# AdaLN block with path attention and FP4 feed-forward on 8 cores: shorter tail of the first attention, halved turns, split rounding and later keys in the second

## Chip, cores and metric

One Trainium2 chip, all 8 of its NeuronCores, one launch, no collectives. Two cores work on each of the 4 batches. The metric is device time in microseconds of the slowest core.

## The reference

Two layers run one after the other on x of shape (4, 512, 128). Each is an attention and a feed-forward part with adaptive layer norm: six modulation rows come from `silu(c) @ wmod`; a part computes `x + gate * f(norm(x) * (1 + scale) + shift)`, and a gate is pushed away from zero to at least 0.25 in size.

- Layer 0, attention: "path" attention, 16 heads of 8 repeated twice to 32. The logits are corrected by a triangular solve over directions w (a delta-rule product of Householder-like steps), then causal softmax, values and an output projection of 256 to 128.
- Layer 1, attention: plain full attention, 16 heads of 64 with biases, no mask.
- Both feed-forward parts: gate, up and down projection (128 to 352 and back) with silu. Activations and weights are rounded to FP4 blockwise: 16 elements share `max|x|/6`, and each element goes to the nearest of 0, 0.5, 1, 1.5, 2, 3, 4, 6.

All arithmetic is float32.

## The kernel before

The program is written by hand per engine, in blocks that end with a barrier of all engines: `start` (modulation, tables, first norm and projections), `sweep` (the triangular part inside chunks of 8 tokens), `path_attention`, `project_out0`, `feed_forward` 0, `full_attention`, `feed_forward` 1, `store`. The order of work on each engine is the order of the code; waits are on counting semaphores. Both cores of a batch compute layer 0 whole; in layer 1 the queries, the feed-forward part and the output are one half of the tokens for each (`own_half`).

**Tail of `path_attention`.** 128 steps (64 chunks of 8 tokens, 2 groups of 16 heads) go through scores, maximum (VectorE), exponentials with row sums (ScalarE), turns by TensorE (`turn`, L870), copies by VectorE (`copy_turned`, L796) and values (`values`, L887). At the end `invert_sums(r)` takes the reciprocal of a group's 64 columns of sums (L978) and spreads it onto a diagonal of 128x512 (L982); `spread_sums(r)` (L897) brings it to the layout of the outputs by a matmul; `extract` (L965, L969) gates and sums the last outputs; `divide(r)` (L987) makes `keep["att"]`. Group 0 goes through all of it first: one tile `rdiag` serves both groups, and VectorE does all but the matmuls. GpSimd's last work there is the gates' arithmetic (L831 to L835).

**`project_out0`.** Eight matmuls (each two records) into one bank, one signal, then gate and residual of 128x512 on VectorE (L1032, L1035). TensorE ends with two calls of the filler `stay_awake` (L1043), a matmul of 128x512 whose result nobody reads.

**`full_attention`.** 8 pairs of heads (`PAIRS`), two tiles of 128 own queries each (`OT`), so M=16 loop steps of 2 heads x 128 queries x 512 keys.
- Projections, n = 0 to 7: TensorE makes one eighth of the values (L1261, 512 columns), the keys of pair n (L1265, 512 columns) and the queries of pair n (L1271, 256 columns). VectorE evacuates values (L1399) and queries (L1401), ScalarE keys with their bias (L1348). The loop waits for all queries, keys and values.
- Loop, n = 0 to 19, on TensorE: `scores(n)` (L1279; two matmuls with 64 rows of contraction each, one per head, into two banks), `values` of one half of a pair at n = 2p+3 and 2p+4 (L1301; the second half also turns the widened reciprocals, L1310), `turn(n-1)` (L1289; 4 transposes of 128x128 for each head).
- VectorE in a step: maximum (L1416), reciprocal of sums at even n (L1420), copy of head 0's turned exponentials (L1410), one rounding step of the weights, scaling of a pair's output (L1429).
- ScalarE in a step: two exponentials with row sums (L1365), copy of head 1's turned exponentials (L1356), copy of the spread reciprocals (L1374).
- GpSimd: one widening copy per pair (L1384).
- `round_weights` rounds layer 1's weights in 27 steps of VectorE, one per step of the code, in three rounds of 9 (gate, up, down weights) that all share five scratch tiles; each waits for the one before by `weights_rounded`. Layer 0's weights were rounded in `path_attention` by `split_round`, in 30 steps, on VectorE and GpSimd in turn.

## Time and profile before

| | us |
|---|---|
| median of 3 runs (lowest, highest) | 412.69 (412.32, 414.67) |
| the profiled execution | 415.08 |
| its span, slowest core (core 6) | 413.3 |
| spans of the other cores | 407.2 to 412.2 |
| TensorE busy in the span | 356.3 (86%) |
| VectorE busy | 323.6 (78%) |
| ScalarE busy | 193.6 (47%) |
| GpSimd busy | 162.4 (39%) |

The profile is of one execution, on its slowest core; times in rows are from the start of the span. The stages follow each other at about 43 (sweep), 107 (path attention), 263.3 (output projection), 267.3 (feed-forward), 299.7 (second attention) and 389.3 us (feed-forward). The granted clock is the share of TensorE's 2.4 GHz that it was given; 0.50 is 1.2 GHz. A busy share says what an engine did, not what it was waited for. In rows, PE is TensorE, PEld its weight loads, DVE VectorE, ACT ScalarE and POOL GpSimd; "issue" and "PEq" are time in which nothing the profile shows was waited for.

### The profile page before, as it was taken

How to read it: one execution, taken by the hardware profiler on the slowest of the kernel's cores; microseconds unless marked ns; L12 is line 12 of the kernel's file. 1: busy time of each engine (PE TensorE's matmuls, PEld its weight loads, DVE VectorE, ACT ScalarE, POOL GpSimd, SP SyncE). 2: the span in 40 equal slices, each digit the busy share in tenths (PEclk: the TensorE clock that was granted, in tenths of full speed). 3: DMA queues.
4: the chain of work that ended last, by engine and by line, in shares of the span. 5: the costliest groups of instructions: out<-in, count | busy, mean ns of one | idle time of the engine just before them, and what ended most of it. 6: DMA issues, size and time to landing. Idle time of an engine off the chain costs nothing. (4 is left out here: it accounts for less than half of the span.)

```text
span 413.3 us, 8022 instructions; the slowest of 8 cores (407.2 to 413.3 us)
## 1 busy us (share of the span) xinstructions
PE 356.3 (86%) x2862; PEld 200.2 (48%) x2862; DVE 323.6 (78%) x762; ACT 193.6 (47%) x563; POOL 162.4 (39%) x197
## 2 busy tenths in 40 slices
PE   2595886778999899999999999878889989998875
PEld 1232454443666556655565555434535445555533
DVE  4587499999877889988887789688666767867594
ACT  1277100104577678878876773022113566564130
POOL 5994256762879778765351470010010000000000
PEclk9999599999856899999999999989989999999999
DMA  6940000000000000000000000000000000000000
GB/s 153 275 157 0 3 0 0 0 2 0 2 3 2 2 2 2 3 3 2 3 2 2 2 2 2 2 1 0 0 0 2 0 0 2 0 2 2 0 0 13
DMA packets 3754, 6.69 MB, mean 16 GB/s; under 512 B 1611, under 2 KB 2635, under 8 KB 3499
## 3 DMA queue, kind: packets, MB, share of 16 engines
q1 hardware_dynamic: 3603, 5.92, 4.9%
q0 software_dynamic: 112, 0.26, 0.4%
q8 instruction: 23, 0.38, 0.4%
q14 instruction: 16, 0.13, 0.1%
HBM read 6.05 MB, written 0.13 MB: 15 GB/s over the span
## 5 line engine op out<-in xcount | busy, mean ns | idle before, releaser
L860 PE MATMUL path_s<-keep_z,path_bdq 64*64 64x32 f32 (+59 forms) x480 | 75.2, 431 | 2.1 <-ACT keep_prob L937 2.1
L852 PE MATMUL path_z<-keep_z,path_bdh 64*64 64x32 f32 (+58 forms) x472 | 70.4, 424 | 0.0
L796 DVE COPY keep_probT<-path_t 128x128 f32<-128x128 f32 (+3 forms) x128 | 56.4, 481 | 14.7 <-PE path_t L870 14.7
L937 ACT ACTIVATE keep_prob<-path_s,path_nmax 128x8 f32<-128x8 f32 (+42 forms) x128 | 60.9, 478 | 11.9 <-DVE path_nmax L959 11.0
L959 DVE TENSOR_REDUCE path_nmax<-path_s 128x1 f32<-128x8 f32 (+42 forms) x128 | 54.8, 428 | 4.4
L925 ACT COPY keep_z<-path_z 128x8 f32<-128x8 f32 (+61 forms) x124 | 43.8, 369 | 23.4 <-PE path_z L852 20.9
L870 PE MATMUL path_t<-keep_ident,keep_prob 128*128 128x128 f32 x320 | 52.8, 297 | 0.7 <-DVE keep_probT L796 0.7
L870 PEld LDWEIGHTS path_t<-keep_ident,keep_prob 128*128 128x128 f32 x320 | 35.3, 147 | 24.3 <-issue 13.9
L678 PE MATMUL sweep_v<-keep_probT,keep_same 128*128 128x512 f32 (+7 forms) x64 | 28.9, 580 | 13.5 <-DVE keep_probT L593 13.4
L852 PEld LDWEIGHTS path_z<-keep_z,path_bdh 64*64 64x64 f32 x472 | 29.5, 151 | 22.8 <-issue 15.0
L547 POOL TENSOR_TENSOR path_bdh<-keep_seen,keep_same 128x256 f32<-128x256 f32 x30 | 25.7, 855 | 28.6 <-PE path_s L860 28.3
L1384 POOL COPY att_wide<-att_rinv 128x256 f32<-128x256 f32 x8 | 3.2, 400 | 73.9 <-DVE att_rinv L1420 73.9
L860 PEld LDWEIGHTS path_s<-keep_z,path_bdq 64*64 64x64 f32 x480 | 29.1, 150 | 4.2 <-ACT keep_prob L937 3.0
L1365 ACT ACTIVATE att_prob<-att_s,att_nmax 128x512 f32<-128x512 f32 x32 | 21.7, 683 | 19.8 <-DVE att_nmax L1416 19.8
L627 ACT ACTIVATE keep_lg<-sweep_l,sweep_masked 128x64 f32<-128x64 f32 x16 | 4.7, 374 | 48.6 <-PE sweep_l L695 48.6
L547 POOL TENSOR_TENSOR path_bdq<-keep_seen,keep_same 128x256 f32<-128x256 f32 x30 | 26.2, 872 | 0.0
L656 POOL TENSOR_TENSOR sweep_kprod<-keep_moved,keep_w 128x64 f32<-128x64 f32 (+6 forms) x14 | 18.7, 1336 | 16.7 <-DVE keep_moved L615 16.6
L937 ACT ACTIVATION_READ_ACCUMULATOR keep_prob<-path_s,path_nmax 128x1 f32 x128 | 25.2, 197 | 0.0
L887 PE MATMUL path_o<-keep_probT,keep_v 128*32 128x128 f32 (+3 forms) x640 | 24.5, 287 | 0.3 <-DVE keep_probT L796 0.3
L957 DVE COPY path_s<-keep_lg 128x8 f32<-128x8 f32 x128 | 20.6, 161 | 3.8 <-PE path_s L860 2.0
L1416 DVE TENSOR_REDUCE att_nmax<-att_s 128x2 f32<-128x1024 f32 x16 | 19.5, 1221 | 4.3 <-PE att_s L1279 4.2
L678 PEld LDWEIGHTS sweep_v<-keep_probT,keep_same 128*128 128x128 f32 x64 | 11.4, 215 | 22.8 <-DVE keep_probT L593 17.4
(262 smaller groups left out, 679.2 us busy)
## 6 DMA issues: line engine op xcount, KB each, us to landing
keep_wqkvT<-in_wqkvT SPq DMA_DIRECT2D x1, 1536.0 KB
keep_wg<-in_wg SPq DMA_DIRECT2D x1, 704.0 KB
start_qkvb<-in_qkvb SPq DMA_DIRECT2D x1, 512.0 KB, 7.2
keep_b_v<-in_b_v SPq DMA_DIRECT2D x1, 512.0 KB
keep_woT<-in_woT SPq DMA_DIRECT2D x1, 512.0 KB
start_wmod<-in_wmod SPq DMA_DIRECT2D x2, 192.0 KB, 6.2
start_wmod<-in_wmod SPq DMA_DIRECT2D x1, 384.0 KB, 5.9
keep_wd<-in_wd SPq DMA_DIRECT2D x1, 352.0 KB
```

The lines of the kernel that those rows point to most:

```text
L547: return eng.tensor_tensor(dst[:].rearrange("p c (h d) -> p c h d", d=HD), src[:, :, k * BCH:(k + 1) * BCH].rearrange("p d c -> p c d").un ...
L678: ins = nc.tensor.matmul(ps_v[g][:, lo:c0 + BANK, :].rearrange("p c n -> p (c n)"), keep["same"][:], prod[g][:, lo:c0 + BANK, :].rearrange ...
L796: nc.vector.tensor_copy(probT[r][kb % 2][:, 0:j, i % BCH, :], ps_t[n % 2][:, 0:j * P].rearrange("p (j f) -> p j f", f=P))\
L852: ins = nc.tensor.matmul(ps_z[n % 2][rows, 0:C * i], block_h(r, i // BCH)[rows, i % BCH, :], now[rows, :], start=True, stop=True)
L860: ins = nc.tensor.matmul(ps_s[n % 3][rows, 0:C * i], block_q(r, i // BCH)[heads, i % BCH, :], now[heads, :], start=True, stop=True)
L870: ins = nc.tensor.transpose(ps_t[n % 2][:, j * P:(j + 1) * P], prob[r][i % BCH][:, j * P:(j + 1) * P], keep["ident"][:])
L887: ins = nc.tensor.matmul(ps_o[q0:q0 + QH * HD, (r * OCH + at) * QH * C:(r * OCH + at + BCH) * QH * C] .rearrange("p (c f) -> p c f", c=BCH ...
L925: nc.scalar.copy(z[r][(i + 1) % 2][:, 0:C * i], ps_z[n % 2][:, 0:C * i]).then_inc(z_copied, 1)
L937: nc.scalar.activation(prob[r][i % BCH][:, 0:size(i)], ps_s[n % 3][:, 0:size(i)], ACT.Exp, bias=nmax[:, col:col + 1], accum_out=rsum[:, co ...
L957: nc.vector.tensor_copy(ps_s[n % 3][:, C * i:size(i)], lg[r][:, C * i:size(i)]).then_inc(own_in, 1)
L959: nc.vector.tensor_reduce(nmax[:, col:col + 1], ps_s[n % 3][:, 0:size(i)], AX_X, ALU.max, negate=True).then_inc(max_done, 1)
L1365: nc.scalar.activation(prob[n % 2][k][:], ps_s[n % 2][:, k, :], ACT.Exp, bias=nmax[:, n, k:k + 1], accum_out=rsum[:, n, k:k + 1]).then_inc ...
```

## The change

1. `path_attention`: the tail leaves the loop. VectorE inverts the sums of both groups in one instruction and makes group 1's diagonal, GpSimd makes group 0's; TensorE spreads group 1, then group 0, then two fillers; the divisions follow in that order.
2. `project_out0`: two banks, two signals, VectorE works in halves of 128x256.
3. `full_attention`, rounding: `round_weights` goes; `split_round` takes the layer and does its 10 steps per round here too: steps 0 to 3 and 5 of a round by VectorE at listed places, 4 and 6 to 9 by GpSimd, listed ahead of its widening copies.
4. `full_attention`, turns: 16 transposes of 64 rows x 128 columns, the upper and the lower 64 query rows into different banks; VectorE copies the bank of the first half of the queries of both heads, ScalarE the other; one signal `t_done` per turn.
5. `full_attention`, order: VectorE rounds and scales ahead of its copy of turned exponentials; ScalarE copies the spread reciprocals at the start of a step.
6. `full_attention`, keys: pairs 4 to 7 are projected at n = 6, 8, 10, 12 of the loop, into the banks of the outputs, with the bias on ScalarE behind the exponentials.

```diff
-                def invert_sums(r):
-                    cols = slice(r * NCH, (r + 1) * NCH)
-                    vec.wait_ge(exp_done, pos[r, NCH - 1] + 1)
-                    nc.vector.reciprocal(rinv[:, cols], rsum[:, cols]).then_inc(rinv_ready, 1)
...
+                def invert_sums():
+                    vec.wait_ge(exp_done, S)
+                    nc.vector.reciprocal(rinv[:], rsum[:]).then_inc(rinv_ready, 1)
+                    vec.wait_ge(rinv_ready, 1)
+                    nc.vector.tensor_tensor(rdiag[1][:], last(rinv[:, NCH:2 * NCH], C), middle(keep["diag8"][:], NCH), ALU.mult)\
+                         .then_inc(rd_ready, 1)
+                pool.wait_ge(rinv_ready, 1)
+                nc.gpsimd.tensor_tensor(rdiag[0][:], last(rinv[:, 0:NCH], C), middle(keep["diag8"][:], NCH), ALU.mult)\
+                    .then_inc(first_rd_ready, 1)
+                spread_sums(1)
+                spread_sums(0)
+                stay_awake(nc, keep, ps_s[0], 2)
+                invert_sums()
+                extract(LAST_OWN)
+                divide(1)
+                divide(0)
...
+        EARLY = PAIRS // 2
+        late_keys_at = {2 * n - 2: n for n in range(EARLY, PAIRS)}
+        first_steps = lambda k: tuple(SPLIT_STEPS * k + step for step in range(4))
+        vector_rounds_at = {0: first_steps(0), 2: (5,), 6: first_steps(1), 7: (SPLIT_STEPS + 5,),
+                            PAIRS + 3: first_steps(2), PAIRS + 5: (2 * SPLIT_STEPS + 5,)}
+        pool_rounds_before = {0: (4, 6, 7, 8, 9, 14, 16, 17, 18, 19), 1: (24,), 2: (26, 27, 28, 29)}
...
+                def project_keys(n):
+                    if n >= EARLY:
+                        pe.wait_ge(oT_ready, n - EARLY + 1)
+                    if n >= 2:
+                        pe.wait_ge(k_read, n - 1)
+                    nc.tensor.matmul(ps_o[n % 2][:], keep["wqkvT"][:, 1, n * P:(n + 1) * P], hT[:], start=True, stop=True)\
+                        .then_inc(k_done, 1)
...
                 def scores(n):
                     p, i = divmod(n, OT)
+                    pe.wait_ge(k_read, max(p + 1, EARLY))
...
-                        if n:
-                            pe.wait_ge(t_copied[k], n)
+                        if n and k == 0:
+                            pe.wait_ge(t_copied[0], n)
+                            pe.wait_ge(t_copied[1], n)
                         for j in range(TT):
-                            ins = nc.tensor.transpose(ps_t[k][:, j * P:(j + 1) * P], prob[n % 2][k][:, j * P:(j + 1) * P],
-                                                      keep["ident"][:])
-                        ins.then_inc(t_done[k], 1)
+                            for a in range(2):
+                                rows, at = slice(a * HALF, (a + 1) * HALF), (k * TT + j) * HALF
+                                ins = nc.tensor.transpose(ps_t[a][:, at:at + HALF], prob[n % 2][k][rows, j * P:(j + 1) * P],
+                                                          keep["ident"][rows, rows])
+                    ins.then_inc(t_done, 1)
...
                 for n in range(END):
                     if n < M:
                         scores(n)
                     if n in (0, 1):
                         stay_awake(nc, keep, ps_o[0], 1)
+                    if n in late_keys_at:
+                        project_keys(late_keys_at[n])
                     if n in values_at:
                         values(*values_at[n])
...
                 for n in range(END):
+                    if n in scale_at:
+                        p = scale_at[n]
+                        act.wait_ge(spread_done, p + 1)
...
+                        nc.scalar.copy(spread[p % 2][:], ps_o[p % 2][:, OT * P:]).then_inc(spread_copied, 1)
                     if n < M:
                         act.wait_ge(max_done, n + 1)
...
+                    if n in late_keys_at:
+                        keep_keys(late_keys_at[n])
+                    if 1 <= n < M + 1:
+                        copy_turned(n - 1)
...
                 for p in range(PAIRS):
+                    for n in pool_rounds_before.get(p, ()):
+                        split_round(nc.gpsimd, keep, 1, n, rounding, weights_rounded)
                     pool.wait_ge(rinv_ready, p + 1)
...
-                    if 1 <= n < M + 1:
-                        copy_turned(n - 1)
-                    if PAIRS + n < WEIGHT_STEPS:
-                        round_weights(nc.vector, vec, keep, 1, PAIRS + n, rounding, weights_rounded)
+                    for step_no in vector_rounds_at.get(PAIRS + n, ()):
+                        split_round(nc.vector, keep, 1, step_no, rounding, weights_rounded)
                     if n in scale_at:
...
                         nc.vector.tensor_tensor(oT[:, p, :], ps_o[p % 2][:, 0:OT * P], spread[p % 2][:], ALU.mult).then_inc(oT_ready, 1)
+                    if 1 <= n < M + 1:
+                        copy_turned(n - 1)
```

## Rows read from the trace of the kernel before

**Rows 1.** Windows, middle of the second attention's loop: us, busy (count) per engine, granted clock, DMA.
```profile
344.90:372.30 27.40, 25.76 (x170) 14.37 (x168) 20.12 (x34) 16.58 (x44) 1.60 (x4) 1.00 0.01 2
```
**Rows 2.** Timeline, tail of path attention: start us, us, engine, line, op, names [idle before].
```profile
256.21 0.54 DVE L978 RECIPROCAL path_rinv<-path_rsum 128x64 f32<-128x64 f32 x1
...
257.85 0.69 DVE L965 TENSOR_TENSOR path_own<-path_o,keep_own 128x512 f32<-128x512 f32 x1 [0.38 <-PE path_o L887]
...
258.58 1.05 DVE L969 TENSOR_REDUCE path_oT<-path_own 128x128 f32<-128x512 f32 x1
...
259.66 0.55 DVE L978 RECIPROCAL path_rinv<-path_rsum 128x64 f32<-128x64 f32 x1
...
262.16 0.69 DVE L987 TENSOR_TENSOR keep_att<-path_oT,path_z 128x512 f32<-128x512 f32 x1 [0.62 <-PE path_z L897]
...
263.28 2.02 PE L1024 MATMUL out_psy<-keep_o_wT,keep_att 128*128 128x128 f32 x16 [0.30 <-PEq L799]
```
**Rows 3.** Timeline, a reciprocal of 128 columns (VectorE) and a product of 128x512 (GpSimd).
```profile
39.62 0.95 DVE L531 RECIPROCAL start_squares<-start_squares 128x128 f32<-128x128 f32 x1
...
209.18 1.04 POOL L808 TENSOR_TENSOR path_own_pool<-path_own_raw,keep_own 128x512 f32<-128x512 f32 x1 [3.98 <-ACT path_own_raw L945]
```
**Rows 4.** Timeline, TensorE at the end of the output projection.
```profile
265.14 1.88 PE L1043 MATMUL out_idle<-keep_wqkvT,keep_ident 128*128 128x512 f32 x4
```
**Rows 5.** Timeline and a window of `att_scale` (VectorE's busy us) in the projections.
```profile
309.33 0.67 DVE L90 TENSOR_REDUCE att_amax<-keep_wg 88x32 f32<-88x512 f32 x1
309.00:316.00 7.00, 0.51 (x2) 0.97 0.01 2
313.14 0.41 PEld L1261 LDWEIGHTS att_t<-keep_wqkvT,att_hT 128*128 128x128 f32 x2
313.56 0.48 DVE L1401 TENSOR_SCALAR att_qT<-att_s,keep_b_qk 128x256 f32<-128x256 f32 x1 [0.60 <-PE att_s L1271]
315.29 0.41 PEld L1261 LDWEIGHTS att_t<-keep_wqkvT,att_hT 128*128 128x128 f32 x2
...
324.84 1.13 PE L1279 MATMUL att_s<-att_kT,att_qT 64*128 64x512 f32 x4 [0.58 <-DVE att_qT L1401]
```
**Rows 6.** Timeline of GpSimd, first and last of four rounding steps of layer 0's weights.
```profile
126.91 1.93 POOL L159 TENSOR_SCALAR path_grid<-path_grid 88x512 f32<-88x512 f32 x1
...
131.62 1.05 POOL L165 TENSOR_TENSOR keep_wg<-path_xn,path_scale 88x512 f32<-88x512 f32 x1
```
**Rows 7.** Feed-forward of layer 0: TensorE's timeline on core 6; window of core 7.
```profile
274.77 0.41 PE L1075 MATMUL ffn_psx<-keep_ident,ffn_h 128*128 128x128 f32 x2 [2.20 <-DVE ffn_h L108]
272.00:278.00 6.00, 3.95 (x9) 2.38 (x10) 5.31 (x16) 2.12 (x3) 0.00 (x0) 0.72 0.00 0
```
**Rows 8.** Timeline, one pair of heads in the second attention's loop.
```profile
361.16 0.58 ACT L1356 COPY att_probT<-att_t 128x512 f32<-128x512 f32 x1
...
361.84 1.08 PE L1301 MATMUL att_o<-att_probT,att_v 128*64 128x256 f32 x8 [0.50 <-issue]
...
362.85 1.09 PE L1289 MATMUL att_t<-keep_ident,att_prob 128*128 128x128 f32 x8
...
363.88 1.13 PE L1279 MATMUL att_s<-att_kT,att_qT 64*128 64x512 f32 x4
...
364.95 0.42 DVE L1429 TENSOR_TENSOR att_oT<-att_o,att_spread 128x256 f32<-128x256 f32 x1 [0.62 <-ACT att_spread L1374]
365.29 1.21 DVE L1416 TENSOR_REDUCE att_nmax<-att_s 128x2 f32<-128x1024 f32 x1
...
367.88 0.58 ACT L1356 COPY att_probT<-att_t 128x512 f32<-128x512 f32 x1
```
**Rows 9.** Timeline, weight loads: 88-column matmuls at full clock, quarter rows at half clock.
```profile
389.25 0.66 PEld L1112 LDWEIGHTS ffn_psm<-keep_ident,keep_wg 88*128 88x128 f32 x8 [1.46 <-issue]
40.63 0.94 PEld L432 LDWEIGHTS start_four<-start_squares,start_expand 32*128 32x128 f32 x16 [1.70 <-DVE start_squares L531]
```
**Rows 10.** Groups of ScalarE, 43 to 108 us (sweep): busy us, mean ns.
```profile
L627 ACT ACTIVATE keep_lg<-sweep_l,sweep_masked 128x64 f32<-128x64 f32 x16 | 4.7, 374 | 48.6 <-PE sweep_l L695 48.6
L632 ACT ACT_TABLE_LOAD x1 | 1.3, 1283 | 5.6 <-PEq L290 5.6
```

More of the change, by code:

```diff
@@ L117, in rounding_tiles, with split_round @@
     return [m.sb(n, [P, nb]) for n in ("amax", "scale", "inv")] + [m.sb(n, [P, nb, BLK]) for n in ("xn", "grid")]
-WEIGHT_STEPS = 3 * QUANT_STEPS
-def round_weights(dve, vec, keep, layer, n, tiles, rounded):
-    k = n // QUANT_STEPS
+SPLIT_STEPS = 10
+def split_round(eng, keep, layer, n, tiles, rounded):
+    k, step = divmod(n, SPLIT_STEPS)
     rows, src = (FR, keep["wg"][:, layer, k, :, :].rearrange("p r d -> p (r d)")) if k < 2 else (P, keep["wd"][:, layer, :])
-    blocks = src.shape[1] // BLK
-    src = src.rearrange("p (n c) -> p n c", c=BLK)
-    if n:
-        vec.wait_ge(rounded, n)
-    quantise_step(dve, n % QUANT_STEPS, src, src, *(t[0:rows, 0:blocks] for t in tiles)).then_inc(rounded, 1)
-SPLIT_STEPS = 10
-def split_round(eng, keep, n, tiles, rounded):
-    k, step = divmod(n, SPLIT_STEPS)
-    rows, src = (FR, keep["wg"][:, 0, k, :, :].rearrange("p r d -> p (r d)")) if k < 2 else (P, keep["wd"][:, 0, :])
     blocks = src.shape[1] // BLK
@@ L737, in path_attention @@
         nmax, rsum, rinv = (m.sb(n, [P, NG * NCH]) for n in ("nmax", "rsum", "rinv"))
-        rdiag = m.sb("rdiag", [P, NCH, C])
+        rdiag = [m.sb(f"rdiag{r}", [P, NCH, C]) for r in range(NG)]
         ps_s = [m.ps(f"s{r}", [P, 512]) for r in range(3)]
@@ L765, in path_attention @@
         extract_at = {pos[NG - 1, ob * OCH + OCH - 1] + LT + 2: ob for ob in range(NCH // OCH)}
-        group_end = {r: pos[r, NCH - 1] + LT + 2 for r in range(NG)}
-        END = group_end[NG - 1] + 4
+        LOOP_END = pos[NG - 1, NCH - 1] + LT + 3
+        END = LOOP_END
         vector_rounds_at = {NG * (BCH + 3 * BCH * k + d): SPLIT_STEPS * k + step
@@ L907, in _ @@
                             values(*values_at[n])
-                        for r in range(NG):
-                            if n == group_end[r] + 1:
-                                spread_sums(r)
-                                stay_awake(nc, keep, ps_s[0], 2 - r)
                     for n in both:
@@ L1001, in _ @@
                         if n in vector_rounds_at:
-                            split_round(nc.vector, keep, vector_rounds_at[n], rounding, weights_rounded)
-                        if extract_at.get(n) == LAST_OWN:
-                            extract(LAST_OWN)
-                        for r in range(NG):
-                            if n == group_end[r]:
-                                invert_sums(r)
-                            if n == group_end[r] + 3:
-                                divide(r)
+                            split_round(nc.vector, keep, 0, vector_rounds_at[n], rounding, weights_rounded)
+                invert_sums()
+                extract(LAST_OWN)
+                divide(1)
+                divide(0)
 def project_out0(nc, keep):
@@ L1016, in project_out0 @@
         y = m.sb("y", [P, TT, D])
-        ps_y, ps_idle = m.ps("psy", [P, 512]), m.ps("idle", [P, 512])
+        ps_y, ps_idle = [m.ps(f"psy{k}", [P, 512]) for k in range(2)], m.ps("idle", [P, 512])
         y_done, y_gated, x_done = (m.sem(n) for n in ("y_done", "y_gated", "x_done"))
@@ L1233, in full_attention @@
         prob = [[m.sb(f"prob{b}{k}", [P, T]) for k in range(2)] for b in range(2)]
-        probT = [[m.sb(f"probT{b}{k}", [P, TT, OT, P]) for k in range(2)] for b in range(2)]
+        probT_both = [m.sb(f"probT{b}", [P, 2, TT, OT, P]) for b in range(2)]
+        probT = [[probT_both[b][:, k] for k in range(2)] for b in range(2)]
         oT = m.sb("oT", [P, PAIRS, OT * P])
@@ L1345, in _, with keep_keys @@
                 nc.scalar.copy(hT[:], ps_t[0][:]).then_inc(hT_ready, 1)
-                for n in range(PAIRS):
+                def keep_keys(n):
                     act.wait_ge(k_done, n + 1)
@@ L1374, in _ @@
                         nc.scalar.copy(spread[p % 2][:], ps_o[p % 2][:, OT * P:]).then_inc(spread_copied, 1)
+                    if n < M:
+                        act.wait_ge(max_done, n + 1)
+                        for k in range(2):
+                            if n >= 2:
+                                act.wait_ge(t_done, n - 1)
+                            nc.scalar.activation(prob[n % 2][k][:], ps_s[n % 2][:, k, :], ACT.Exp, bias=nmax[:, n, k:k + 1],
+                                                 accum_out=rsum[:, n, k:k + 1]).then_inc(exp_done, 1)
+                    if n in late_keys_at:
+                        keep_keys(late_keys_at[n])
+                    if 1 <= n < M + 1:
+                        copy_turned(n - 1)
             @block.gpsimd
```

67 lines of the change are left out of this document (30 added, 37 removed).

## The prediction

> **What bounds the kernel now.** Two views, in this order. The windows by stage come first: in the middle of the second attention's loop TensorE is busy for 25.76 of 27.40 us, GpSimd for 1.60 [rows 1]. The reader should see that TensorE is nearly full and GpSimd nearly free. Then the timeline of each stretch tells which wait ends last.
>
> In the tail the last matmuls of the values are behind by 257.8, and a row of VectorE steps follows: a reciprocal at 256.21, the gate of the last outputs at 257.85, its sum, a second reciprocal at 259.66 and the second division at 262.16; the output stage begins at 263.28 [rows 2]. VectorE bounds it.
>
> The projections go at TensorE's pace: 2.15 us per step (313.14 to 315.29), in which 512+512+256 columns pass without a gap [rows 5].
>
> In the loop one pair of heads takes 6.72 us from a copy of ScalarE to the same copy one pair later (361.16 to 367.88) [rows 8]. The chain in it: copy 0.65, values 1.04 (361.81 to 362.85), turn 1.03 (to 363.88), scores 1.07 (to 364.95), a scaling of VectorE that stands ahead of the maximum, so that this starts at 365.29, 1.22 for the maximum, some 1.37 for the exponentials. Every second pair is 6.98, 6.85 on average. Each of TensorE's blocks holds 0.86 us of columns and 0.17 to 0.2 around them.
>
> **The change part by part.**
>
> *Tail.* Now one reciprocal over 128 columns, which costs 0.95 [rows 3] from 256.25 to 257.2; VectorE's diagonal (128x512 like the gate, 0.69 [rows 2]) to 257.95 while GpSimd makes the other in about 1.04 (its product of 128x512 [rows 3]), to 258.4, its queue being empty. Both matmuls go from 258.0 to 259.85. The gate (0.69) and the sum (1.05) [rows 2] end at 259.85, the divisions (0.69 each) at 261.3. TensorE's two fillers (0.86 each) end at 261.7. Before, the second division ended at 262.85 and the stage at 263.28 less 0.3; now 262.0 for the start of the next. **-1.3**; bounds -1.6 (fillers hidden) and -0.6 (GpSimd's product at twice its row).
>
> *Output projection.* Two halves let VectorE finish 0.5 earlier, but TensorE's fillers end the stage (265.14 to 267.02 [rows 4]), and they are unchanged. **0**; bounds -0.5 and +0.2.
>
> *Projections.* Four key matmuls of 0.86 leave: steps 4 to 7 cost TensorE 1.29 each, so it would be done some 3.4 us sooner, near 320.5. VectorE is not: the rounding is a serial chain over two engines. GpSimd's steps 6 to 9 take 5.8 us (126.91 to 132.68 [rows 6]), and they start when VectorE has done its step 5 behind the queries of n=2, which are read at 313.56 for 0.48 [rows 5]: the step takes some 0.41 more, to 314.5, and GpSimd ends at 320.4. (Step 4, GpSimd's at about 311 to 312, is done by then.) At n=6 VectorE waits for them ahead of its step 10, with the last values and queries queued behind it. Then four steps: 0.67 for the reduction, 0.51 for the scale and the reciprocal together [rows 5], a fourth on 32 columns that I take as 0.18, and gaps, 1.55 in all. Then the last values (0.69, as the gate) and queries (0.48), and the first scores at 323.25 against 324.84 [rows 5]. **-1.6**; bounds -3.4 (no wait on GpSimd) and -0.4 (GpSimd 20% slower). GpSimd's steps 16 to 19 end at 329.4, ahead of the first use of its widened sums and of step 20. The table of exponentials is loaded once for 1.28 us, before the loop too; in the sweep 16 Identity activations follow such a load without another one [rows 10], so the key biases inside the loop bring none.
>
> *The clock.* TensorE now has nothing between 320.5 and 323.25. The row to read beside it is in the feed-forward stage: after 2.20 us of idleness at 272.6 to 274.8 the granted clock fell, and not on this core alone: between 272 and 278 the mean is 0.72 on core 7, and 0.72 to 0.77 on each of the eight. 0.72 [rows 7] is a mix of 2.4 and 1.2 GHz that costs 0.28x6=1.7 us of TensorE's time if all of it is needed. A gap of 2.75 is longer. Some of the slow stretch falls into waits for VectorE and the two fillers. **+1.1**; bounds 0 (no fall) and +1.7. The Trainium skill, "TensorE: Matmul & The Clock Gate", Part 1, has the array throttled by default and released by activity; the trace agrees, and by that rule the gap that this change opens speaks against it.
>
> *Turning in halves.* A turn was 8 transposes of 128 columns; it is 16 of 64, on the upper and lower 64 rows into two banks. The scores show that two such halves run side by side: four records of 512 columns in 1.07 [rows 8]. Then the columns need 0.43. Weight loads may bind: eight loads of 128 columns each take 0.66 less 0.14 over seven, 0.074 each, with 88-column matmuls; 16 loads into quarter rows took 0.94 at half clock [rows 9], so loads of different rows overlap. Per pair of halves 0.054 to 0.074, per turn 0.43 to 0.59: I take 0.50, 0.36 less than now. Upper bound: sixteen loads one after the other at 0.107, 1.71.
>
> Turn and scores now use the same halves of rows. The projections have no gap between unlike matmuls of one shape [rows 5], so I take off 0.18 more where scores follow a turn; the loop below gains 3.0 with it and 1.9 without, and the whole sum would be -3.7. The Trainium skill, "TensorEngine Tiling (Array Packing)", Key Properties, says that changing the tiling mode drains the engine; no row has turn and scores in one shape. By that rule the drain between them goes, as I take it.
>
> *VectorE's and ScalarE's order.* The scaling goes ahead of the copy, out of the way of the maximum: -0.35 in odd steps.
>
> *Keys in the loop.* Steps 6, 8, 10 and 12 each get a matmul (0.86+0.17) and a bias on ScalarE (0.69 as in the projections) between the exponentials and the copy that the next values wait for: +0.72 on the chain.
>
> *The loop's sum.* Ordinary pair: 6.85-0.54-0.35=5.96, TensorE 5.5. Pair with a key: 5.96+0.72=6.68, TensorE 6.5, so about 6.7, 0.15 less than now. Steps 0 to 2: -0.5. 2 to 4: -0.54, and +0.2 for four rounding steps. 4 to 6: -0.89. Four key pairs: -0.6. The end, two turns with no scores behind: -0.7. **-3.0**; bounds -4.5 and +1.3 (below).
>
> Sum -1.3-1.6+1.1-3.0 = -4.8. The profiled execution took 415.08 us (span 413.3 on the slowest core) and would take 410.3. It stands 2.4 above the median of 412.69, which becomes **407.9**. 0.5%, about what a measurement of this kernel can tell from no change, is 2.1 us.
>
> **The rivals.**
> *The clock holds and GpSimd keeps up.* For it: core clocks after shorter gaps differed. Against: eight of eight fell after 2.20. -1.3-1.6-3.0=-5.9, with the loop at its bound -7.4: 406.8 to 405.
> *The turns gain nothing* (loads bind at the present 0.86). Then the keys are only moved: ordinary pair -0.35, key pair 6.85-0.35+0.72=7.2, +0.35 four times, -0.35 at steps 4 to 6, +0.2 for rounding: loop +1.3. Sum -1.3-1.6+1.1+1.3=-0.5: 412.2. For it: 16 loads where there were 8. Against: [rows 9].
> *Slower:* halves that don't run side by side. Each turn 1.71, +0.85 sixteen times, and 4x1.03 for keys with no slack to take them: loop about +14, sum 412.7+12=425. It decides as soon as a turn costs over 0.03 more than today's 1.03. Against it: the scores' overlap [rows 8] and the quarter rows [rows 9].
> *The change does not do what it says* in one part: the output halves, which I count as 0.
>
> **How the numbers follow.** Forecast 0.67, better 0.12, flat 0.15, slower 0.06. The range reaches from the better case with most of its bounds, 404.2, to 411.3, which takes in the forecast with no gain by shape, the full clock cost and GpSimd's bound, and leaves out the slower case and half of the flat. Faster by over 0.5%: the first two but 0.01, 0.78; within: 0.15; slower: 0.07.
>
> **What would show it.** Right: second division ended and output stage begun 1.3 earlier; VectorE waiting for GpSimd ahead of its second reduction of the weights, TensorE idle 2.5 to 3 us ahead of the first scores and a granted clock of 0.5 behind it; a turn of 0.6 to 0.7 from its start to the scores; pairs of 6.0 without and 6.7 with a key. Wrong: turns of over 0.9, key pairs above 7, a table load in the loop, or projections that end 3 us sooner.

## The result, and the profile after

The changed kernel takes **406.92 us** (median of 4 runs, 405.93 to 407.38); the kernel before took 412.5 beside it (4 runs). The ratio is 0.9852, with a 95% interval of 0.9817 to 0.9887; by the medians alone the gain is 5.6 us, by the ratio 6.1. Now and then a run takes some per cent longer because the cores of one die get a lower clock; ratios leave such runs out. The forecast was 407.9, with a range of 404.2 to 411.3.

The profiled execution took 405.93 us, its span 404.1 on the slowest core, core 3; the other cores took 398.5 to 404.1. It is 9.15 us shorter than the profiled execution before, and 3.6 of these lie in stages that the change doesn't touch: core 3 began its tail that much sooner, at a mean granted clock of 0.98 instead of 0.92 in the sweep (43 to 110 us). So whole spans of single executions can't be set against each other. What can is the length of each stage on each core. This table has it for all eight cores, worked out from the timeline of each core, always from start to start: the tail from the last read of the sums behind an exponential of the path attention to the first output matmul; from there to the first matmul of the values; the projections from there to the first scores; the loop from the first scores to the second attention's own first output matmul. Where two numbers stand, TensorE's granted clock was 1.0 in the stage on the cores of the first, and fell at or just ahead of it on those of the second.

```
                    tail   to 1st values  projections  loop
before              9.1    41.7 to 42.0   18.0 / 19.7  59.1
after               7.8    40.5 to 41.8   16.0 / 17.7  56.2 / 57.8
cores with 2nd, before                    4 of 8       none
cores with 2nd, after                     3 of 8       4 of 8 (the slowest too)
```

So the tail gave 1.3, the stretch to the first values some 0.2 on the seven cores where the clock falls in it (it fell on all eight before), the projections 2.0, the loop 2.9, and a new fall of the clock took 1.7 back on half of the cores. That is -4.7 on a core where it falls and -6.4 on one where it holds.

Behind the loop there is a difference that no part of the change is aimed at. From its end to the issue of the store of the output it is 26.6 us on every core, before and after. But the store lands 2.35 to 2.75 us behind its issue on the cores of the trace before, and 1.71 to 1.73 on those of the trace after. In the list of DMA issues (out<-in, engine, op, count, KB, us from issue to landing) of core 6 before and core 3 after:

```profile
out_x<-keep_x_own SPq DMA_DIRECT2D x1, 128.0 KB, 2.4
out_x<-keep_x_own SPq DMA_DIRECT2D x1, 128.0 KB, 1.7
```

The twelve traces of the experiments have 1.71 to 1.89. The kernel before was profiled in one execution only, so it stays open whether these 0.6 to 1.0 us belong to the change or to that execution. With them the sums are about -5.5 and -7.2, and what whole runs moved by (-5.6 or -6.1) lies between.

The tail, in the timeline of core 3 of the changed kernel (start us, us, engine, line, op, names, idle time before):

```profile
252.62 0.94 DVE L966 RECIPROCAL path_rinv<-path_rsum 128x128 f32<-128x128 f32 x1
253.59 0.69 DVE L968 TENSOR_TENSOR path_rdiag<-path_rinv,keep_diag 128x512 f32<-128x512 f32 x1
253.70 1.51 POOL L824 TENSOR_TENSOR path_rdiag<-path_rinv,keep_diag 128x512 f32<-128x512 f32 x1 [11.00 <-DVE path_rinv L966]
...
254.98 1.05 DVE L958 TENSOR_REDUCE path_oT<-path_own 128x128 f32<-128x512 f32 x1
...
256.07 1.28 DVE L973 TENSOR_TENSOR keep_att<-path_oT,path_z 128x512 f32<-128x512 f32 x2
256.23 1.88 PE L1029 MATMUL path_s<-keep_wqkvT,keep_ident 128*128 128x512 f32 x4
...
258.41 2.02 PE L1007 MATMUL out_psy<-keep_o_wT,keep_att 128*128 128x128 f32 x16 [0.30 <-PEq L786]
```

The reader should see one reciprocal where two stood [rows 2], both divisions directly behind the sum, and the two fillers as the last work ahead of the barrier. GpSimd's product took 1.51, not the 1.04 of [rows 3]; it ends at 255.21, when TensorE is still at the other group's matmul (until 255.30), so this costs nothing.

What stands ahead of the first scores, in the same timeline:

```profile
313.94 1.06 POOL L151 TENSOR_TENSOR keep_wg<-att_xn,att_scale 88x512 f32<-88x512 f32 x1
...
314.53 0.47 DVE L1416 TENSOR_SCALAR att_qT<-att_s,keep_b_qk 128x256 f32<-128x256 f32 x1
...
315.03 0.68 DVE L133 TENSOR_REDUCE att_amax<-keep_wg 88x32 f32<-88x512 f32 x1
...
316.44 0.68 DVE L1414 TENSOR_TENSOR att_v<-att_t,keep_b_v 128x512 f32<-128x512 f32 x1
...
317.04 0.47 DVE L1416 TENSOR_SCALAR att_qT<-att_s,keep_b_qk 128x256 f32<-128x256 f32 x1
...
317.56 2.05 PE L1280 MATMUL att_s<-att_kT,att_qT 64*128 64x512 f32 x4 [1.96 <-DVE att_qT L1416]
```

VectorE does not wait for GpSimd: the product that its reduction reads ends at 315.00, and so does its own evacuation of queries. Its four rounding steps (315.03 to 316.5) stand ahead of the last values and queries. TensorE is idle for 1.96, and the same scores that take 1.13 elsewhere take 2.05. Windows of that core around it, and of 26.77 us of the loop in which three of the four keys are projected (us, busy (count) of PE, PEld, DVE, ACT and POOL, granted clock, DMA):

```profile
316.00:320.00 4.00, 2.44 (x5) 0.94 (x6) 2.24 (x6) 0.00 (x0) 2.85 (x2) 0.70 0.00 0
320.00:324.00 4.00, 4.00 (x26) 1.20 (x25) 2.10 (x2) 1.68 (x5) 3.69 (x4) 0.87 0.00 0
324.00:328.00 4.00, 2.70 (x30) 1.07 (x26) 3.20 (x5) 3.31 (x10) 0.40 (x1) 1.00 0.00 0
340.03:366.80 26.77, 26.45 (x248) 12.57 (x244) 17.68 (x25) 18.70 (x49) 1.83 (x5) 1.00 0.01 2
```

The granted clock behind the idle time is 0.70 on average over the first of these windows, a mix of 2.4 and 1.2 GHz, and 1.00 from 324 on. In the loop TensorE is busy for 26.45 of 26.77 us: it binds these pairs. One of them:

```profile
337.04 1.13 PE L1256 MATMUL att_o<-att_hT,keep_wqkvT 128*128 128x512 f32 x2
...
338.10 1.08 PE L1307 MATMUL att_o<-att_probT,att_v 128*64 128x256 f32 x8
...
339.48 0.71 PE L1293 MATMUL att_t<-keep_ident,att_prob 64*128 64x64 f32 x16
...
340.03 1.08 PE L1280 MATMUL att_s<-att_kT,att_qT 64*128 64x512 f32 x4
...
341.17 1.08 PE L1307 MATMUL att_o<-att_probT,att_v 128*64 128x256 f32 x8
...
342.19 0.72 PE L1293 MATMUL att_t<-keep_ident,att_prob 64*128 64x64 f32 x16
...
342.74 1.08 PE L1280 MATMUL att_s<-att_kT,att_qT 64*128 64x512 f32 x4
...
343.75 1.13 PE L1256 MATMUL att_o<-att_hT,keep_wqkvT 128*128 128x512 f32 x2
```

From the start of a turn to the start of the scores it is 0.55 (339.48 to 340.03); it was 1.03 [rows 8]. From one key matmul to the next it is 6.71. The maxima of this core at even steps give the other periods: 325.12, 331.14, 337.16, so 6.02 for each of the two pairs ahead of the keys.

### The profile page after: what moved, and what is told of

Read it like the earlier page. It is cut to its first block and busy times, and to the rows that moved or that the text cites. A ratio compares the mean times of both kernels' runs of the same rounds, so it can differ in the third digit from the quotient of the medians.

```text
span 404.1 us, 8287 instructions; the slowest of 8 cores (398.5 to 404.1 us)
## 1 busy us (share of the span) xinstructions
PE 346.5 (86%) x2988; PEld 191.4 (47%) x2988; DVE 317.8 (79%) x750; ACT 193.0 (48%) x563; POOL 181.5 (45%) x213
## 5 line engine op out<-in xcount | busy, mean ns | idle before, releaser
L842 PE MATMUL path_z<-keep_z,path_bdh 64*64 64x32 f32 (+58 forms) x472 | 69.5, 419 | 0.0
L783 DVE COPY keep_probT<-path_t 128x128 f32<-128x128 f32 (+3 forms) x128 | 56.4, 481 | 14.6 <-PE path_t L860 14.5
L664 PE MATMUL sweep_v<-keep_probT,keep_same 128*128 128x512 f32 (+7 forms) x64 | 25.9, 528 | 15.2 <-DVE keep_probT L579 15.2
L642 POOL TENSOR_TENSOR sweep_kprod<-keep_moved,keep_w 128x64 f32<-128x64 f32 (+6 forms) x14 | 18.7, 1337 | 15.3 <-DVE keep_moved L601 15.2
L664 PEld LDWEIGHTS sweep_v<-keep_probT,keep_same 128*128 128x128 f32 x64 | 10.1, 189 | 24.6 <-DVE keep_probT L579 19.2
L1029 PE MATMUL ffn_psx<-keep_wqkvT,keep_ident 128*128 128x512 f32 x46 | 21.1, 592 | 0.0
```

Of the source, the lines that this page charges most:

```text
L664: ins = nc.tensor.matmul(ps_v[g][:, lo:c0 + BANK, :].rearrange("p c n -> p (c n)"), keep["same"][:], prod[g][:, lo:c0 + BANK, :].rearrange ...
L783: nc.vector.tensor_copy(probT[r][kb % 2][:, 0:j, i % BCH, :], ps_t[n % 2][:, 0:j * P].rearrange("p (j f) -> p j f", f=P))\
L842: ins = nc.tensor.matmul(ps_z[n % 2][rows, 0:C * i], block_h(r, i // BCH)[rows, i % BCH, :], now[rows, :], start=True, stop=True)
L1029: nc.tensor.matmul(bank[:], keep["ident"][:], keep["wqkvT"][:, 0, 0:512], start=True, stop=True)
```

## The experiments

Each kernel is the changed one with the edit shown; each ran in five rounds beside the kernel before. They ran in three sets, each on a chip of its own. The changed kernel itself gave 0.9852 with the result, 0.9812 in the first set and 0.9854 in the third; the second set (full turns, old order, old tail, one more filler) has no run of it. So 0.4% (1.7 us) between kernels of different sets says little, and what an edit does is read from the length of its stage on all eight cores, in one profiled execution each. Two parts were not undone by themselves: the output projection in halves and the split rounding.

### The changed kernel again

> The changed kernel again, as the measure for the three beside it. Both theories: 1.3 to 1.8% faster than the kernel before. By the theory of the forecast (A) its slowest core is one whose granted clock falls ahead of the loop: the first scores to the first output matmul take 57.8 us there and 56.1 on cores where the clock holds. By the rival (R: the clock fall hides behind VectorE's waits) the two kinds of cores would not differ by over 0.5 us in that stretch.

Measured: 405.81 us, ratio 0.9812 (0.9797 to 0.9826). Projections 16.0 or 17.7, loop 56.2 on six cores and 57.8 on two, one of them the slowest of the eight. So the rival, no difference of over 0.5 between the two kinds of cores, is out. Which cores fall changes from execution to execution, the two lengths don't.

### All keys back ahead of the loop

```diff
-        EARLY = PAIRS // 2
+        EARLY = PAIRS
```

> All eight key projections ahead of the loop again, the rest as changed. Theory A (each key in the loop is on its chain and costs 0.7 us; ahead of the loop four of them cost 2.0 us of the projections and close the gap in front of the loop): a pair in the loop takes 6.0 us in place of 6.7, the loop 56.1 - 2.8 = 53.3 us, the projections 18.0 in place of 16.0, no clock fall; 0.8 us less on a core whose clock held and 2.5 less on one whose clock fell, so the median falls by 1.5 to 2.5 us. Rival (R: the keys' move is what earns the gain of the projections, and the loop has room for them): the loop stays within 1 us of 56.1 and the median rises by 1 to 2 us.

Measured: ratio 0.9811 (0.9791 to 0.983), beside 0.9812 of the control in the same set. Loop 53.8 to 53.9 on all eight cores, projections 18.3 or 20.0. So the loop gains 2.3 and the projections lose 2.3: moving the keys is a wash. It also shows where the change's gain in the projections comes from: with the keys back they take 18.3, against 18.0 in the kernel before, so the keys' move gave 2.3 there and the rest of the change cost 0.3. A key costs 2.3/4=0.58 in the loop and the same ahead of it: the later pairs take 6.13 here and 6.71 with a key. What the move does change is the clock: with the keys back TensorE is idle for 0.81 ahead of the first scores instead of 1.96, and the clock fell there on no core. In the control of this set it fell on two of eight only, so there was little to win, and the ratio shows nothing of it. The loop and the projections came within 0.5 of the theory's numbers; the gain of 1.5 to 2.5 us in the median did not come.

### Two fillers in the idle time

```diff
-                pe.wait_ge(q_read, PAIRS)
                 pe.wait_ge(k_read, EARLY)
+                stay_awake(nc, keep, ps_o[0], 2)
+                pe.wait_ge(q_read, PAIRS)
```

> Two idle matmuls of 128x512 put on TensorE between the last projection and the first scores, where it waits 2 us for VectorE; nothing else is changed. Theory A (the idle time makes the granted clock fall, and the fall costs 1.7 us on the cores that it meets): all cores hold 2.4 GHz from there on, the loop takes 56.1 us on all eight, the median falls by 1.0 to 1.7 us. Rival (R: the clock falls because of the stretch with little work at the start of the stage, or its cost is hidden): some cores still fall within 5 us ahead of the first scores, and the median moves by under 0.6 us.

Measured: ratio 0.9803 (0.9789 to 0.9818), loop 56.2 to 56.4 on all eight cores, the clock 1.0 at its start on all. TensorE in the timeline of core 5:

```profile
316.77 1.88 PE L1029 MATMUL att_o<-keep_wqkvT,keep_ident 128*128 128x512 f32 x4
...
318.89 1.13 PE L1280 MATMUL att_s<-att_kT,att_qT 64*128 64x512 f32 x4 [0.24 <-DVE att_qT L1417]
```

The idle time falls from 1.96 to 0.24, and the scores take 1.13 again. With the same data and the same waits, work that nobody reads takes the 1.7 away: it is the idle time that lets the clock fall, and 57.8 less 56.2, 1.6 to 1.7, is all it costs. The median did not show it: 1.0 to 1.7 us less were expected, and the ratio is 0.09% (0.4 us) below the control's, with intervals that overlap.

### VectorE's second round of weight steps behind the projections

```diff
-        vector_rounds_at = {0: first_steps(0), 2: (5,), 6: first_steps(1), 7: (SPLIT_STEPS + 5,),
-                            PAIRS + 3: first_steps(2), PAIRS + 5: (2 * SPLIT_STEPS + 5,)}
+        vector_rounds_at = {0: first_steps(0), 2: (5,), PAIRS: (SPLIT_STEPS, SPLIT_STEPS + 1),
+                            PAIRS + 1: (SPLIT_STEPS + 2, SPLIT_STEPS + 3), PAIRS + 2: (SPLIT_STEPS + 5,),
+                            PAIRS + 4: first_steps(2), PAIRS + 6: (2 * SPLIT_STEPS + 5,)}
```

> The second round of the weights' rounding leaves the projections: its first two steps on VectorE come in step 0 of the loop, the next two in step 1, the sixth in step 2; the third round's follow two pairs later. Theory A (the second round's 1.4 us on VectorE stand between the last queries and the first scores): the projections take 14.5 us in place of 16.0, TensorE idles 0.6 us in place of 2.0 ahead of the first scores, no clock fall; the loop is 0.3 to 0.8 longer than 56.1 for the steps it takes in. In all 0.7 to 1.2 us less on a core whose clock held, 2.4 to 2.9 less on one whose clock fell. Rival (R: what was taken from VectorE comes back as waits for GpSimd in the loop): the loop is 1.5 us longer or more and the median moves by under 0.6 us.

Measured: 404.34 us, ratio 0.9781 (0.9767 to 0.9796), which is outside the control's interval. The projections take 14.8 where the clock holds (16.0 before the edit), the loop 56.6 on all. On core 1:

```profile
314.40 0.69 DVE L1415 TENSOR_TENSOR att_v<-att_t,keep_b_v 128x512 f32<-128x512 f32 x1 [0.21 <-PE att_t L1264]
...
315.00 0.47 DVE L1417 TENSOR_SCALAR att_qT<-att_s,keep_b_qk 128x256 f32<-128x256 f32 x1
315.53 1.13 PE L1281 MATMUL att_s<-att_kT,att_qT 64*128 64x512 f32 x4 [0.74 <-DVE att_qT L1417]
...
328.93 0.52 DVE L133 TENSOR_REDUCE att_amax<-keep_wd 128x22 f32<-128x352 f32 x1 [0.16 <-POOL keep_wg L151]
...
329.29 0.44 PE L1317 MATMUL att_o<-keep_ident,att_wide 128*128 128x128 f32 x2 [0.87 <-POOL att_wide L1400]
```

Now the last values wait for TensorE (0.21), not for VectorE's own queue, and the idle time is 0.74. The price is in the loop: GpSimd's steps come later, its widening copy stands behind them, and TensorE waits 0.87 for it once. 1.2 gained, 0.4 to 0.5 lost, and with an idle time of 0.74 no fall of the clock ahead of the scores.

### The turns in full again

```diff
-                            for a in range(2):
-                                rows, at = slice(a * HALF, (a + 1) * HALF), (k * TT + j) * HALF
-                                ins = nc.tensor.transpose(ps_t[a][:, at:at + HALF], prob[n % 2][k][rows, j * P:(j + 1) * P],
-                                                          keep["ident"][rows, rows])
+                            ins = nc.tensor.transpose(ps_t[k][:, j * P:(j + 1) * P], prob[n % 2][k][:, j * P:(j + 1) * P],
+                                                      keep["ident"][:])
...
```

The two copies behind it (ScalarE, VectorE) go back to one head's bank each.

> Only the turns go back to eight transposes of 128x128, each head into its own bank; everything else stays as in the changed kernel. Theory A (the halves run side by side and lie on the chain): from the start of a turn to the start of the scores 1.03 us instead of 0.55, so 5.96 + 0.48 = 6.4 for an ordinary pair and twice that, TensorE-bound, for one with a key, 6.71 + 0.8 = 7.5; over 16 turns the loop from the first scores to the output matmul goes from 56.1 to between 61 and 64 us where the clock holds, and the median rises by 4.5 to 7.5 us. Rival (the turns were not on the chain, and the loop's gain came from the new order of work on VectorE and ScalarE): loop 57.5 us or less and the median up by less than 1.5.

Measured: 411.77 us, ratio 0.9977 (0.9955 to 0.9999); loop 61.2 to 61.3 where the clock holds, 62.8 to 62.9 where it falls. On core 1:

```profile
346.47 1.09 PE L1291 MATMUL att_t<-keep_ident,att_prob 128*128 128x128 f32 x8
347.50 1.13 PE L1280 MATMUL att_s<-att_kT,att_qT 64*128 64x512 f32 x4
348.67 1.22 DVE L1430 TENSOR_REDUCE att_nmax<-att_s 128x2 f32<-128x1024 f32 x1 [0.38 <-PE att_s L1280]
...
356.14 1.22 DVE L1430 TENSOR_REDUCE att_nmax<-att_s 128x2 f32<-128x1024 f32 x1 [0.38 <-PE att_s L1280]
```

The turn is back at 1.03 and a pair with a key at 7.47, where 7.5 was expected. Without this one part the loop is 5.1 us longer than in the changed kernel, and nearly all of what the change brings is gone.

### VectorE's old order

```diff
+                    if 1 <= n < M + 1:
+                        copy_turned(n - 1)
                     for step_no in vector_rounds_at.get(PAIRS + n, ()):
                         split_round(nc.vector, keep, 1, step_no, rounding, weights_rounded)
...
-                    if 1 <= n < M + 1:
-                        copy_turned(n - 1)
```

> Only VectorE's order in a step of the loop goes back: the copy of turned exponentials ahead of rounding and scaling. Theory A (the scaling stands ahead of the maximum and delays it by 0.35 in every second step): loop 56.1 + 8 x 0.2 to 0.35, so 57.7 to 58.9 us where the clock holds, the median up by 1.5 to 2.8. Rival (TensorE binds the pairs with a key, and the scaling finds room in the others): loop below 57, the median up by less than 0.5 or not at all.

Measured: 408.29 us, ratio 0.9881 (0.9849 to 0.9912); loop 57.9 to 58.1 where the clock holds, so +1.85. On core 1, which is the slowest:

```profile
338.14 0.69 DVE L1426 COPY att_probT<-att_t 128x512 f32<-128x512 f32 x1 [1.78 <-PE att_t L1293]
...
339.00 0.42 DVE L1445 TENSOR_TENSOR att_oT<-att_o,att_spread 128x256 f32<-128x256 f32 x1
339.33 1.22 DVE L1432 TENSOR_REDUCE att_nmax<-att_s 128x2 f32<-128x1024 f32 x1
339.47 1.13 PE L1256 MATMUL att_o<-att_hT,keep_wqkvT 128*128 128x512 f32 x2 [0.46 <-DVE att_oT L1445]
```

The scaling stands between copy and maximum again, and here it does two things: the maximum starts late, and TensorE waits (0.46) for the bank of the outputs that the scaling reads, because the keys go into it. The pairs with a key take 6.88 to 6.97 instead of 6.71.

### The old tail

`path_attention` is that of the kernel before; all else is as changed.

> Only the path attention is as before the change; the rest stays. Theory A (the tail's 1.3 us lie on the path that sets the end): from the last exponential to the output stage 9.1 us instead of 7.8, later stages unchanged, the median up by 1.3 (0.9 to 1.7). Rival (the barrier or the fillers behind take the gain back, or the clock in the feed-forward stage depends on it): the median up by less than 0.4.

Measured: 407.83 us, ratio 0.9867 (0.9838 to 0.9897). The tail takes 9.0 to 9.1 on all eight cores instead of 7.8, the projections and the loop have their two lengths. The stage says 1.3. The ratio lies 0.13 to 0.55% above the three of the changed kernel, and 1.3 us are 0.32%: it agrees and can't decide. And part of the rival is seen: in the feed-forward stage TensorE is idle for 1.84 ahead of the first turn of h instead of 1.97, as one product of VectorE (L227 in both, two instructions) takes 0.62 instead of 0.75, and the clock fell there on two of eight cores, where it fell on five to eight in the eleven profiled executions with the new tail and an idle time of 1.97. A fall costs 0.9 to 1.3 there, and on three cores of all traces it was 2.3. So a core can lose with the new tail most of what it gains by it. Whether that belongs to the tail, and why the same product takes longer, stays open.

### One more filler at the start of the second attention

The kernel of the late rounds, with:

```diff
-                stay_awake(nc, keep, ps_t[0], 3)
+                stay_awake(nc, keep, ps_t[0], 4)
```

> The kernel with VectorE's second round of weight steps moved behind the projections (e3_late_rounds), with four instead of three filler matmuls at the start of the second attention. Theory A (the idle time of 1.2 us at the start of the stage lets the clock fall on half of the cores, which costs those 1.7 us of projections): with a filler of 0.86 us in it the projections take 14.8 us on all eight cores, the granted clock in them is 1.0 everywhere, and the median is 1 to 1.7 us below that of e3_late_rounds. Rival (the clock falls because of what came before in the feed-forward stage, or in the second gap of 0.7 us behind the turns of h): the cores still split into 14.8 and 16.5, and the median is within 0.4 us of e3_late_rounds.

Measured: 403.28 us, ratio 0.9761 (0.9729 to 0.9793). The projections take 14.8 on all eight cores, at clock 1.0. How it stands to the late rounds alone was measured again on one chip, with two more kernels.

### Four kernels side by side

The last of them has, on top of that,

```diff
-                stay_awake(nc, keep, ps_x, per + 2)
+                stay_awake(nc, keep, ps_x, 3 * per)
                 pe.wait_ge(weight_copied, 4)
```

in `feed_forward`, which makes six fillers instead of four in layer 0 and leaves three in layer 1.

> The changed kernel itself, beside the three that follow on one chip: median 1.85% below the kernel before (1.5 to 2.2), projections 16.0 or 17.7 us and loop 56.1 or 57.8 by core, as the clock falls or not.

> The same kernel as e3_late_rounds, once more beside its control. Theory A (the second round of weight steps on VectorE was what stood ahead of the last values and queries): projections 14.7 or 16.5 us by core, loop 56.6 on all, median 0.8 to 1.6 us below the control. Rival (that gain was of that chip and call): within 0.3 us of the control.

> The same kernel as f4_late_awake. Theory A (one more filler keeps the clock from falling at the start of the stage): projections 14.7 us and clock 1.0 on all eight cores again, and the median 0.5 to 1.7 us below g2_late_rounds. Rival (no effect on the time of the slowest core): within 0.3 us of it.

> g3_late_awake with two more filler matmuls (six instead of four) in layer 0's feed-forward part, in TensorE's idle time of 1.97 us ahead of the first turn of h. Theory A (that idle time lets the clock fall, and the fall costs 1.2 us on nearly every core): the granted clock from 6 us behind the start of that stage to 10 us behind is 1.0 on all eight cores, the time from the output stage to the first values is 40.4 to 40.6 us on all instead of 40.4 to 41.8, and the median falls by 0.8 to 1.3 against g3_late_awake. Rival (the clock falls anyway, or the slow cores are slow for another reason): still 41.5 to 41.8 on most cores, median within 0.3 us.

```
                     ratio   95% interval      to 1st values       projections   loop
changed kernel       0.9854  0.9818 to 0.9891  41.5 to 41.8        16.0 / 17.7   56.2 / 57.8
late rounds          0.9781  0.9753 to 0.9808  40.5 / 41.5 to 41.7 14.8 / 16.5   56.6
+ 4th filler         0.9764  0.9732 to 0.9795  40.5 / 41.5 to 41.8 14.8          56.6
+ FFN fillers        0.9744  0.9715 to 0.9773  40.5                14.8          56.6 to 56.8
```

The reader should see each fall of the clock go where a filler fills the idle time. First the late rounds on core 5, one of three where the clock fell: the start of the stage in the timeline, and then the window around it:

```profile
299.20 0.66 PE L1324 MATMUL att_t<-keep_ident,att_h 128*128 128x128 f32 x4 [1.24 <-DVE att_h L227]
```

```profile
298.00:304.00 6.00, 4.12 (x10) 2.02 (x11) 2.67 (x7) 0.86 (x2) 0.00 (x0) 0.77 0.00 0
```

With the fourth filler, core 0, the timeline of TensorE in the feed-forward part and at the start of the stage, and windows around both:

```profile
270.25 0.41 PE L1061 MATMUL ffn_psx<-keep_ident,ffn_h 128*128 128x128 f32 x2 [1.97 <-DVE ffn_h L108]
...
299.41 0.66 PE L1324 MATMUL att_t<-keep_ident,att_h 128*128 128x128 f32 x4 [0.38 <-DVE att_h L227]
```

```profile
266.00:276.00 10.00, 7.19 (x18) 3.58 (x16) 8.09 (x24) 2.68 (x5) 0.00 (x0) 0.83 0.00 1
298.00:304.00 6.00, 4.94 (x16) 2.38 (x15) 3.48 (x10) 1.27 (x2) 0.11 (x1) 1.00 0.00 0
```

The idle time of 1.24 is 0.38, and the clock there 1.00 instead of 0.77; the other gap, 1.97, is still open, and the clock behind it 0.83. With six fillers in the feed-forward part, the timeline of core 5 and the window of core 0:

```profile
270.86 0.41 PE L1061 MATMUL ffn_psx<-keep_ident,ffn_h 128*128 128x128 f32 x2 [0.26 <-DVE ffn_h L108]
```

```profile
266.00:276.00 10.00, 8.32 (x26) 4.21 (x25) 9.28 (x24) 3.42 (x6) 0.00 (x0) 1.00 0.00 0
```

In this window the clock is 0.83 on seven of the eight cores with four fillers and 1.00 on all eight with six, and the seven gain 1.0 to 1.3 us each. The late rounds gain 0.73% (3.0 us) on the control, with intervals apart; 0.8 to 1.6 us were expected, and in the first set it was 0.31% (1.3 us). The stages have room for 0.8 on a core whose clock held and 2.4 on one where it fell, so the 3.0 are not explained in full. The two added groups of fillers do in their stages what was expected on every core. The ratio moves by 0.17% and 0.20% (0.7 and 0.8 us), at the lower end of the 0.5 to 1.7 and 0.8 to 1.3 us that were expected, with intervals that overlap: by itself it shows neither. The cores still reach the output stage at 254.9 to 259.6 in the last kernel, so the slowest core is chosen by earlier stages too, and can be one that had held its clock here; how much of a gain that hides was not shown. The last kernel is 1.1% below the changed one and 2.6% below the kernel before, the fastest of those tried.

## Why the prediction came out as it did

Direction and range held; the mechanism of the largest term held too. Two steps missed, the wait for GpSimd and the single number for the clock; on a core where the clock falls they nearly cancel. Two differences that the forecast did not have came on top: some 0.2 ahead of the first values and the store's landing. So that the total came within 1.0 is in part luck. Of the signs listed, three did not come: VectorE waiting for GpSimd, an idle time of 2.5 to 3 (1.96), and a turn of 0.6 to 0.7 up to the scores (0.55).

- **Tail, -1.3.** Measured -1.3 on eight cores (9.1 to 7.8), as a stage; what of it reaches the end, when the clock in the feed-forward stage is counted, the old tail's run leaves open. Inside it the price of GpSimd's product was wrong, 1.51 for 1.04, while VectorE's products ran beside it. It is hidden behind the other group's matmul, and the fillers end the stage as forecast.
- **Output projection, 0.** The output stage takes 4.04 before and after. But behind it TensorE is idle for 1.97 ahead of the first turn of h, where it was 2.20 [rows 7], and with it the stretch to the first values is some 0.2 shorter. The idle time is shorter with the old tail too (1.84), so it comes with another part; the halves were not undone, and which part it is stays open.
- **Projections, -1.6; measured -2.0.** The step that failed is "VectorE waits for them ahead of its step 10". GpSimd's steps took what was said, but VectorE gets there at the same moment: GpSimd ends 15.1 us behind the first matmul of the values (299.9 to 315.00), where 15.3 was forecast (305.1 to 320.4), and VectorE is busy with evacuations that follow TensorE until then. What delays the last values and queries is VectorE's own four steps. The late rounds show it: with these four moved, 1.2 us go, and GpSimd's queue up to there is as it was.
- **The clock, +1.1.** The direction held and the size is two-valued. It falls on four of eight cores in the profiled execution and costs 1.7 there, the upper bound; the others pay nothing. The gap was forecast at 2.75 and is 1.96, and "eight of eight fell after 2.20" did not carry over to it. The sum took one number between the two ends where there is a chance for each core. The Trainium skill, "TensorE: Matmul & The Clock Gate", Part 1, has activity release the throttle; the fillers agree with it: with work in the gap the clock was 1.0 on eight of eight cores, without it on six in the control of the same set.
- **The loop, -3.0; measured -2.9**, from 59.1 to 56.2. That it agrees to a tenth is luck, as the errors of its parts cancel. Between the maxima (core 6 before, core 1 after) steps 0 to 2 gave -0.37 for -0.5, 2 to 4 -0.52 for -0.34, 4 to 6 -1.19 for -0.89, the four key pairs -0.56 for -0.6, and the end -0.28 for -0.7. The turn was taken at 0.50 and the drain between unlike shapes at 0.18. Measured, a turn that scores follow takes 0.55 to them, and one that values of another shape follow (368.49 to 369.13 on core 3) 0.64. So halving gives 1.03 - 0.64 = 0.39, and the same shape 0.09 more, half of what was taken off. The Trainium skill, "TensorEngine Tiling (Array Packing)", Key Properties, says that a change of mode drains the engine; the 0.09 agrees with it in direction, and no run sets the drain apart from what else differs between the two places. A key was priced at 0.72 on the chain, or 6.5 on TensorE; it costs 0.58 against all keys ahead of the loop, and 6.71 a pair as forecast, but bound by TensorE (26.45 of 26.77), not by the chain. Pairs without a key take 6.02 where 5.96 stood, and 6.13 later on, with all keys ahead of the loop.
- **Parts against each other.** Undone alone, the turns cost 5.1 in the loop and the order 1.85; together that is more than the 5.3 which the loop gains with all keys ahead of it (59.1 to 53.8), so they overlap. What the split rounding gave of it is not known. The order was priced at 0.35 in odd steps, 2.8 in all. The keys' move was priced at 4 x 0.72 = 2.9 in the loop against 1.6 in the projections; it is 2.3 against 2.3.
- **The median.** The stages that the forecast counts give -4.5 on a core that falls and -6.2 on one that holds, against -4.8; the 0.2 and the store make it about -5.5 and -7.2. The median moved by -5.6, and 406.92 is 1.0 below the forecast of 407.9.

Not tried: all keys ahead of the loop together with the late rounds. TensorE is idle for only 0.81 ahead of the scores there, so at best 18.3 - 0.8 + 53.8 = 71.3 us, about what the late rounds take with keys in the loop (14.8 + 56.6 = 71.4), before the 0.4 to 0.5 is added that the late rounds cost the loop.

## What to carry to other kernels

Where TensorE binds a loop or its turns lie on the chain, transposes of 128x128 in fp32 can be cut into two halves of rows that run side by side; here that was worth more than moving matmuls out of one stage into another, which only moves their time. Before moving work out of a stage, look at what the shortened engine will then wait for, and how long: 1.2 to 2 us of an idle TensorE cost 0.9 to 1.7 us more in the clock behind them on two to eight of the eight cores, and fillers in the gap took that back. On a program whose time is the slowest of eight cores, judge an edit by the length of its stage on every core; the whole time may not show a gain of 1 us.

## What the runs showed of the hardware

- Sixteen transposes of 64 rows (profile form 64*128, 64x64) took 0.55 us from their start to the next scores, eight of 128 by 128 took 1.03: halves of rows run side by side, with their loads.
- The clock's fall is not the same on all cores after the same gap. In the executions profiled here it fell on two to five of eight after 1.96 us of idle time ahead of the first scores, on two to six after 1.24 at the start of the stage, on two after 1.84, five to eight after 1.97 and eight after 2.20 in the feed-forward part, and on none after 0.81 or 0.74 ahead of the scores or 0.38 at the start of the stage. Its price in the second attention was always 1.6 to 1.7. In the feed-forward part it was 0.9 to 1.3, and 2.3 on three cores in all, where the mean granted clock over 10 us was 0.66 instead of 0.83.
- GpSimd's product of 128x512 with a broadcast input took 1.51 us on all eight cores while VectorE ran products of its own, and 1.04 in [rows 3]; which of the differences between the two makes it longer was not shown.
- The same store of 128 KB at the end of the program landed 2.35 to 2.75 us behind its issue on the cores of one execution and 1.71 to 1.89 on those of thirteen others, of other kernels with the same code there.
